# Time mixing: the reciprocal of the denominators moved from VectorE to GpSimd as a power, and the ratio formed one turn later

## The chip, the cores and the metric

The kernel runs on one core of one Trainium2 chip. A core has a TensorE (PE, matrix products), a VectorE (DVE), a ScalarE (ACT), a GpSimd (POOL) and a SyncE (SP) that here only starts transfers. The engines have queues of their own and meet through semaphores.
## The reference, cut to what matters

A small network runs on 32 sequences of 256 tokens with 128 channels. Six blocks follow each other, each on the layer-normalized x: a mixture of experts, attention, the same mixture, an attention with experts, the time mixing below, and the attention with experts again. The change is in time mixing alone:

```
def _L1_attn_ref(xq, ...):
    x = xq
    xx = jnp.pad(x, ((0, 0), (1, 0), (0, 0)))[:, :T]
    k = einsum(x * time_mix_k + xx * (1 - time_mix_k), Wk)
    v = einsum(x * time_mix_v + xx * (1 - time_mix_v), Wv)
    r = einsum(x * time_mix_r + xx * (1 - time_mix_r), Wr)
    sr = jax.nn.sigmoid(r)
    kc = jnp.exp(jnp.minimum(k, RWKV_K_CLAMP)).transpose(0, 2, 1)
    kv = kc * v.transpose(0, 2, 1)
    wkv = dconv(kv)
    wk = dconv(kc) + RWKV_K_EPS
    out = sr * (wkv / wk).transpose(0, 2, 1)
    return jnp.einsum('btc,dc->btd', out, Wo)
```

`dconv` is a causal convolution along time whose weights fall off exponentially, with an own weight (time_first) for the current token. It can be computed as a scan.

## The kernel before, in words

The whole x, 64 tiles of 128 tokens by 128 channels, stays in SBUF as `X`. Each block of the network is a phase with its own queues on every engine, and a barrier stands between phases. Time mixing is the function `rwkv` (tiles of it carry `_r` in the profile). It makes n = 32 turns, one for each sequence of 256 tokens; inside a turn, tiles have channels on the 128 partitions and the 256 tokens along a row.

`slots` writes the same turn for every engine: a body with the parts `prev` (work on sequence t-1), `cur` (t), `nxt` (t+1) and `pre` (t+2). The first turns and the last ones are written out, the middle ones are a loop of two turns each. What runs when on an engine is the order of code in its body; between engines, it is the waits on semaphores that count turns.

- DVE, in order: `pre` normalizes the two tiles of sequence t+2 (xn, L885). `cur` scans the keys (sk, L892), forms kv (L893; it reads PSUM, and PE may then write there again), the denominator den (L895) and scans kv (skv, L896). `nxt` clamps the next keys out of PSUM (kmin, L900). `cur` goes on: epsilon is added to den (L902), the numerator num is formed (L903) and multiplied by 1 + th (L905), then the reciprocal of den (inv, L906) and o = num * 0.5 * inv (L908). `prev` adds the output product of t-1 into X (L912) and takes the statistics for the next normalization (L917). `ch.step` in the text waits until the instruction in it has finished.
- PE: the six projections for t+1 (L820, L821, to pkv and pr), the output product of t-1 from o (L827, to pO) and the transposes of t+2 (L833, to px).
- ACT: tanh of r (th, L852; sigmoid(r) = 0.5 * (1 + tanh(r/2))), exp of kmin (kc, L854), the copy of px to xs (L858).
- POOL has no part in this phase. In the first and third phase it forms `hidl_f` by a subtraction (L370).

Of the kernel before, what the change touches and what calls it, by code (L numbers as in the profile page):

```python
# [10 lines left out]
ALU = mybir.AluOpType  # L11
ACT = mybir.ActivationFunctionType
AX = mybir.AxisListType

P = 128
# [7 lines left out]
def after(eng, sem, count):  # L23

    if isinstance(count, int) and count <= 0:
        return
    eng.wait_ge(sem, count)
# [41 lines left out]
def slots(eng, n, body, ahead=1):  # L69

    turns = max(0, (n - ahead - PEELED) // 2)
    looped = range(PEELED, PEELED + 2 * turns)
    more = (True,) * (ahead - 1)
    for t in range(-ahead, n + 1):
        if t not in looped:
            body(t, t % 2, t > 0, 0 <= t < n, *(0 <= t + k < n for k in range(1, ahead + 1)))
        elif t == PEELED:  # L80
            with eng.Fori(0, turns) as i:
                body(2 * i + PEELED, PEELED % 2, True, True, True, *more)
                body(2 * i + PEELED + 1, 1 - PEELED % 2, True, True, True, *more)
# [677 lines left out]
def rwkv(nc, K, T, seq, name):  # L761
# [6 lines left out]
    n = K.tiles // R  # L768
    CLAMP, KEPS = 60.0, 1e-8
    with ExitStack() as c:  # L770
        sb = lambda nm, s, dt=F32: c.enter_context(nc.sbuf_tensor(f"{nm}_{name}", s, dt))
        ps = lambda nm, s, dt=F32: c.enter_context(nc.psum_tensor(f"{nm}_{name}", s, dt))
        raw = sb("raw", [P, 4, P])
        wT = sb("wT", [P, 4, P])
        mix, omix = sb("mix", [P, 3]), sb("omix", [P, 3])
        tdec, first, decay = sb("tdec", [P, 1]), sb("first", [P, 1]), sb("decay", [P, 1])
# [4 lines left out]
        kmin, kv = sb("kmin", [P, seq]), sb("kv", [P, seq])  # L781
        kc, th, o = ([sb(f"{k}{i}", [P, seq]) for i in range(2)] for k in ("kc", "th", "o"))
        sk, skv = sb("sk", [P, seq + 1]), sb("skv", [P, seq + 1])
        den, num, inv = sb("den", [P, seq]), sb("num", [P, seq]), sb("inv", [P, seq])
        pkv = [ps(f"pkv{i}", [P, 2, seq]) for i in range(2)]
        px, pr, pO, pw = ps("px", [P, seq]), ps("pr", [P, seq]), ps("pO", [P, R, D]), ps("pw", [P, 4, P])
        s = c.enter_context(semaphores(nc, name, (
            "loaded", "w_turned", "w_ready", "setup", "set_chain", "xn_ready", "xn_turned", "xs_ready",
            "w_mixed", "proj_done", "kmin_ready", "kc_ready", "th_ready", "chain", "kv_ready", "o_ready", "out_done",
            "x_written", "turn")))  # L790
        block = c.enter_context(nc.Block())

        @block.sync
        def _(sp):
            for i, w in enumerate(("Wk", "Wv", "Wr", "Wo")):
                sp.dma_start(raw[:, i, :], T[f"L1_attn_{w}"]).then_inc(s["loaded"], 16)
            for i, w in enumerate(("k", "v", "r")):
                sp.dma_start(mix[:, i:i + 1], T[f"L1_attn_time_mix_{w}"].rearrange("a b c -> c (a b)")).then_inc(s["loaded"], 16)
            sp.dma_start(tdec[:], T["L1_attn_time_decay"]).then_inc(s["loaded"], 16)
            sp.dma_start(first[:], T["L1_attn_time_first"]).then_inc(s["loaded"], 16)  # L800
# [37 lines left out]
        @block.scalar  # L838
        def _(act):
            act.wait_ge(s["loaded"], LOADS)  # L840
            act.activation(tdec[:], tdec[:], ACT.Exp).then_inc(s["set_chain"], 1)
            act.wait_ge(s["set_chain"], 1)
            act.activation(decay[:], tdec[:], ACT.Exp, scale=-1.0)
            act.activation(first[:], first[:], ACT.Exp).then_inc(s["setup"], 1)
            act.wait_ge(s["w_turned"], 1)
            act.copy(wT[:], pw[:]).then_inc(s["w_ready"], 1)

            def body(t, par, prev, cur, nxt, pre):
                if nxt:
                    act.wait_ge(s["proj_done"], t + 2)  # L850
                    after(act, s["o_ready"], t)
                    act.activation(th[1 - par][:], pr[:], ACT.Tanh, scale=0.5).then_inc(s["th_ready"], 1)  # L852
                    act.wait_ge(s["kmin_ready"], t + 2)
                    act.activation(kc[1 - par][:], kmin[:], ACT.Exp).then_inc(s["kc_ready"], 1)  # L854
                if pre:
                    act.wait_ge(s["xn_turned"], t + 3)
                    after(act, s["proj_done"], t + 1)
                    act.copy(xs[par][:, 1:seq + 1], px[:]).then_inc(s["xs_ready"], 1)  # L858

            slots(act, n, body, ahead=2)  # L860

        @block.vector
        def _(v):
            for i in range(2):
                v.memset(xs[i][:, 0:1], 0.0)
            v.memset(sk[:, 0:1], 0.0)
            v.memset(skv[:, 0:1], 0.0)
            v.wait_ge(s["loaded"], LOADS)
            v.tensor_scalar(omix[:], mix[:], -1.0, 1.0, ALU.mult, ALU.add)
            v.wait_ge(s["setup"], 1)  # L870
            v.tensor_copy(decays[:], decay[:].to_broadcast([P, seq])).then_inc(s["set_chain"], 1)
            v.wait_ge(s["set_chain"], 2)
            v.wait_ge(s["w_ready"], 1)
            for i in range(3):
                v.tensor_scalar(wnow[:, i, :], wT[:, i, :], mix[:, i:i + 1], None, ALU.mult)
                m = v.tensor_scalar(wbefore[:, i, :], wT[:, i, :], omix[:, i:i + 1], None, ALU.mult)
            m.then_inc(s["w_mixed"], 1)
            ch = Chain(v, s["chain"], 3)

            def body(t, par, prev, cur, nxt, pre):  # L880
                if pre:
                    after(v, s["xn_turned"], t + 2)
                    for j in range(R):
                        i = (t + 2) * R + j
                        m = v.tensor_scalar(xn[:, j, :], K.X[:, i, :], K.mean[:, i, :], K.rstd[:, i, :],  # L885
                                            ALU.subtract, ALU.mult)
                    m.then_inc(s["xn_ready"], 1)
                if cur:
                    ch.begin(t)
                    after(v, s["o_ready"], t)  # L890
                    v.wait_ge(s["kc_ready"], t + 1)
                    v.tensor_tensor_scan(sk[:, 1:seq + 1], decays[:], kc[par][:], 0.0, ALU.mult, ALU.add)  # L892
                    v.tensor_tensor(kv[:], kc[par][:], pkv[par][:, 1, :], ALU.mult).then_inc(s["kv_ready"], 1)  # L893
                    v.wait_ge(s["kv_ready"], t + 1)
                    v.scalar_tensor_tensor(den[:], kc[par][:], first[:], sk[:, 0:seq], ALU.mult, ALU.add)  # L895
                    ch.step(v.tensor_tensor_scan(skv[:, 1:seq + 1], decays[:], kv[:], 0.0, ALU.mult, ALU.add))  # L896
                if nxt:
                    v.wait_ge(s["proj_done"], t + 2)
                    after(v, s["kc_ready"], t + 1)
                    v.tensor_scalar(kmin[:], pkv[1 - par][:, 0, :], CLAMP, None, ALU.min).then_inc(s["kmin_ready"], 1)  # L900
                if cur:
                    v.tensor_scalar(den[:], den[:], KEPS, None, ALU.add)  # L902
                    ch.step(v.scalar_tensor_tensor(num[:], kv[:], first[:], skv[:, 0:seq], ALU.mult, ALU.add))  # L903
                    v.wait_ge(s["th_ready"], t + 1)
                    v.scalar_tensor_tensor(num[:], th[par][:], 1.0, num[:], ALU.add, ALU.mult)  # L905
                    ch.step(v.reciprocal(inv[:], den[:]))  # L906
                    after(v, s["out_done"], t - 1)
                    v.scalar_tensor_tensor(o[par][:], num[:], 0.5, inv[:], ALU.mult, ALU.mult).then_inc(s["o_ready"], 1)  # L908
                    ch.end()
                if prev:  # L910
                    v.wait_ge(s["out_done"], t)
                    v.tensor_tensor(K.X[:, bass.ds((t - 1) * R, R), :], pO[:], K.X[:, bass.ds((t - 1) * R, R), :],  # L912
                                    ALU.add).then_inc(s["x_written"], 1)
                    v.wait_ge(s["x_written"], t)
                    v.sem_inc(s["turn"], 1)
                    for j in range(R):
                        v.bn_stats(K.stats[:, (t - 1) * R + j, :], K.X[:, (t - 1) * R + j, :])  # L917

            slots(v, n, body, ahead=2)

# [946 lines left out]
```

## Time and profile before

| | us |
|---|---|
| median of 3 runs | 4425.52 (4419.38 to 4429.72) |
| the profiled execution | 4420.68 |
| its span | 4418.9 |

The span is what the profiler saw between the first and the last instruction; the execution's own time is a little longer. Time mixing lies between about 2911 and 3170 us of the span. A busy share over the whole kernel mixes phases with different limits, so the share within this stretch is what tells about the phase.

### The profile page before, as it was taken

The page shows a single profiled execution, that of the slowest core. Times are in us where ns is not written, and L with a number is a line of the kernel's source. Part 1 is how long each engine was busy: PE and PEld are TensorE (multiplying, and loading weights), DVE is VectorE, ACT ScalarE, POOL GpSimd, SP SyncE. Part 2 cuts the span into 40 slices and gives each one's busy share as a digit, 9 for nine tenths or more (in the row PEclk, how much of TensorE's full clock was granted, in tenths as well). Part 3 has the DMA queues.
Part 4 walks back from the last instruction along what each step waited for, and adds up shares of the span by engine and source line. Part 5 has one row for each costly group of instructions (what it writes and reads, how often), then busy time and mean ns, then how long its engine had stood idle before and what let it go on. Part 6 is the DMA issues. An engine that isn't in the chain of part 4 may idle for free. (4 is left out here: it accounts for less than half of the span.)

```text
span 4418.9 us, 71735 instructions
## 1 busy us (share of the span) xinstructions
PE 3489.9 (79%) x19883; PEld 2516.8 (57%) x19883; DVE 3247.3 (73%) x8543; ACT 2083.0 (47%) x4005; POOL 1450.0 (33%) x1902
## 2 busy tenths in 40 slices
PE   4999999879999996989898739446488888896490
PEld 3666666556666664666666536234356666665360
DVE  5777777667777776887888656679778888886366
ACT  3555554445555453555555526411145555554262
POOL 2555555014545453222323163200022222233440
PEclk8999999989999997999999859668699999996695
DMA  2000000000000000000000012100000000001112
GB/s 75 1 1 0 0 0 0 1 0 1 1 0 0 0 0 4 1 0 0 0 0 0 20 47 65 54 7 0 4 1 0 0 0 0 0 0 39 57 54 79
DMA packets 72069, 56.85 MB, mean 13 GB/s; under 512 B 10282, under 2 KB 64242, under 8 KB 71922
## 3 DMA queue, kind: packets, MB, share of 16 engines
q1 hardware_dynamic: 60578, 34.58, 3.0%
q0 software_dynamic: 9216, 19.19, 1.2%
q10 hardware_dynamic: 2128, 1.37, 0.1%
q8 instruction: 63, 1.03, 0.1%
q14 instruction: 84, 0.69, 0.1%
HBM read 31.18 MB, written 23.90 MB: 12 GB/s over the span
## 5 line engine op out<-in xcount | busy, mean ns | idle before, releaser
L370 POOL TENSOR_TENSOR hidl_f<-hid_f,hidh_f 128x512 fp32r<-128x512 f32 x512 | 672.5, 1314 | 715.9 <-ACT hidh_f L444 691.4
L486 DVE TENSOR_TENSOR gated_f<-silu_f,pu_f 128x512 f32<-128x512 f32 x512 | 350.1, 684 | 316.4 <-PE pw_f L397 243.8
L444 ACT CAST hidh_f<-hid_f 128x512 fp32r<-128x512 f32 x512 | 317.8, 621 | 405.3 <-DVE hid_f L493 404.8
L1318 DVE TENSOR_REDUCE nmax_g2a<-p_g2a 128x2 f32<-128x512 f32 x512 | 350.2, 685 | 111.7 <-PE p_g2a L1050 107.2
L1318 DVE TENSOR_REDUCE nmax_g1a<-p_g1a 128x2 f32<-128x512 f32 x512 | 350.2, 685 | 111.4 <-PE p_g1a L1050 107.1
L456 ACT ACTIVATE silu_f<-pg_f 128x512 f32<-128x512 f32 x512 | 306.2, 598 | 260.9 <-PE pg_f L381 254.1
L1022 POOL CAST keysD_g1a<-kw_g1a 32x256 fp32r<-32x256 f32 x512 | 214.0, 418 | 575.8 <-DVE kw_g1a L1277 553.3
L1022 POOL CAST keysD_g2a<-kw_g2a 32x256 fp32r<-32x256 f32 x512 | 214.0, 418 | 575.2 <-DVE kw_g2a L1277 552.8
L493 DVE TENSOR_TENSOR hid_f<-gated_f,pw_f 128x512 f32<-128x512 f32 x512 | 351.0, 685 | 31.4 <-DVE X L512 7.9
L1217 ACT ACTIVATE probs_g2a<-p_g2a 128x512 f32<-128x512 f32 x512 | 293.1, 596 | 130.8 <-PE p_g2a L1066 130.3
L1217 ACT ACTIVATE probs_g1a<-p_g1a 128x512 f32<-128x512 f32 x512 | 293.1, 596 | 129.5 <-PE p_g1a L1066 129.0
L379 PE MATMUL po_f<-hidh_f,wdh 128*128 128x512 f32 x512 | 301.4, 589 | 3.1 <-POOL hidl_f L370 3.1
L379 PE MATMUL pg_f<-xTh_f,wgh 128*128 128x512 f32 x512 | 218.9, 428 | 66.3 <-ACT wT_f L468 54.0
L1066 PE MATMUL p_g2a<-qb_g2a,keysD_g2a 128*128 128x256 f32 x1024 | 261.9, 337 | 0.8 <-ACT probs_g2a L1217 0.3
L1066 PE MATMUL p_g1a<-qb_g1a,keysD_g1a 128*128 128x256 f32 x1024 | 261.8, 337 | 0.8 <-ACT probs_g1a L1217 0.3
L379 PE MATMUL pu_f<-xTh_f,wuh 128*128 128x512 f32 x512 | 214.0, 418 | 19.3 <-DVE hid_f L493 19.3
L1050 PE MATMUL p_g1a<-keysD_g1a,qa_g1a 128*128 128x512 f32 x512 | 207.6, 407 | 1.3 <-DVE nmax_g1a L1318 1.3
L1050 PE MATMUL p_g2a<-keysD_g2a,qa_g2a 128*128 128x512 f32 x512 | 207.6, 407 | 1.3 <-DVE nmax_g2a L1318 1.3
L381 PE MATMUL pu_f<-xTh_f,wul 128*128 128x512 f32 x512 | 205.8, 402 | 0.0
L381 PE MATMUL pg_f<-xTh_f,wgl 128*128 128x512 f32 x512 | 205.6, 402 | 0.0
L380 PE MATMUL pg_f<-xTl_f,wgh 128*128 128x512 f32 x512 | 205.1, 401 | 0.0
L380 PE MATMUL pu_f<-xTl_f,wuh 128*128 128x512 f32 x512 | 204.7, 400 | 0.0
(556 smaller groups left out, 8839.9 us busy)
## 6 DMA issues: line engine op xcount, KB each, us to landing
xb_g1e<-moe_sorted SPq DMA_DIRECT2D x72, 66.0 KB, 1.8
xb_g2e<-moe_sorted SPq DMA_DIRECT2D x72, 66.0 KB, 1.8
yg_g1e<-moe_result SPq DMA_DIRECT2D x8, 512.0 KB, 4.1
yg_g2e<-moe_result SPq DMA_DIRECT2D x8, 512.0 KB, 4.0
out_dram<-X SPq DMA_DIRECT2D x1, 4096.0 KB, 15.9
moe_result<-yb_g1e,xb_g1e POOLq DMA_INDIRECT x72, 2.2
moe_result<-yb_g2e,xb_g2e POOLq DMA_INDIRECT x72, 2.2
w_g1e<-in_L_ffn_w_dram SPq DMA_DIRECT2D x1, 1024.0 KB, 6.1
```

What stands on the lines that cost most here:

```text
L370: pool.tensor_tensor(hidl[p % HB][:], hid[p % 2][:], hidh[p % HB][:].bitcast(F32), ALU.subtract).then_inc(s["hidl_ready"], 1)
L379: pe.matmul(to, w[0], x[0][:], start=start, stop=False)
L380: pe.matmul(to, w[0], x[1][:], start=False, stop=False)
L381: return pe.matmul(to, w[1], x[0][:], start=False, stop=stop)
L444: act.copy(hidh[p % HB][:], hid[p % 2][:]).then_inc(s["hidh_ready"], 1)
L486: v.tensor_tensor(gated[p % 2][:], silu[p % 2][:], pu[p % 2][:], ALU.mult).then_inc(s["gated_done"], 1)
L493: v.tensor_tensor(hid[p % 2][:], gated[p % 2][:], pw[p % 2][:], ALU.mult).then_inc(s["hid_done"], 1)
L1022: m = pool.tensor_copy(keysD[par][ROWS * i:ROWS * (i + 1), g, i, :], kw[par][ROWS * i:ROWS * (i + 1), g, :])
L1050: pe.matmul(p1[u % 2][:], qa[par][:, g, r * P:(r + 1) * P], keysD[par][:, g, 2 * pair:2 * pair + 2, :], start=True, stop=True).then_inc(s[ ...
L1066: m = pe.matmul(p2[h % 2][:, kt, :], keysD[par][:, g, i, kt * P:(kt + 1) * P], qb[par][:, g, :], start=True, stop=True)
L1217: act.activation(probs[b % PB][:], p2[b % 2][:], ACT.Exp, scale=SM).then_inc(s["exp_done"], 1)
L1318: v.tensor_reduce(nmax[:, g, r, 2 * pair:2 * pair + 2], p1[u % 2][:], AX.X, ALU.max, negate=True).then_inc(s["nmax_done"], 1)
```

## The change

POOL gets a part in each turn: when den is ready (new semaphore `den_ready`), it computes inv = den to the power -1 against a column of -1 (`ALU.pow`). DVE drops the reciprocal. Its o is formed in the `prev` part of the following turn, ahead of the scan, as num * inv, after waits for `inv_ready` and `num_ready`. den, num and inv get two buffers each, so that a turn's values outlive it. The factor 0.5 goes into the output weights in the setup. DVE's chain has two steps a turn instead of three.

```
-        den, num, inv = sb("den", [P, seq]), sb("num", [P, seq]), sb("inv", [P, seq])
+        den, num, inv = ([sb(f"{k}{i}", [P, seq]) for i in range(2)] for k in ("den", "num", "inv"))
+        minus = sb("minus", [P, 1])
...
+        @block.gpsimd
+        def _(pool):
+            pool.memset(minus[:], -1.0).then_inc(s["pturn"], 1)
+            pool.wait_ge(s["pturn"], 1)
+
+            def body(t, par, prev, cur, nxt, pre):
+                if cur:
+                    pool.wait_ge(s["den_ready"], t + 1)
+                    after(pool, s["o_ready"], t - 1)
+                    pool.sem_inc(s["pturn"], 1)
+                    pool.tensor_tensor(inv[par][:], den[par][:], minus[:].to_broadcast([P, seq]), ALU.pow).then_inc(s["inv_ready"], 1)
+
+            slots(pool, n, body, ahead=2)
...
-            act.copy(wT[:], pw[:]).then_inc(s["w_ready"], 1)
+            act.copy(wT[:, 0:3, :], pw[:, 0:3, :])
+            act.activation(wT[:, 3, :], pw[:, 3, :], ACT.Copy, scale=0.5).then_inc(s["w_ready"], 1)
...
+                if prev:
+                    v.wait_ge(s["inv_ready"], t)
+                    v.wait_ge(s["num_ready"], t)
+                    v.sem_inc(s["turn"], 1)
+                    after(v, s["out_done"], t - 2)
+                    v.tensor_tensor(o[1 - par][:], num[1 - par][:], inv[1 - par][:], ALU.mult).then_inc(s["o_ready"], 1)
                 if cur:
                     ch.begin(t)
-                    after(v, s["o_ready"], t)
                     v.wait_ge(s["kc_ready"], t + 1)
...
                 if cur:
-                    v.tensor_scalar(den[:], den[:], KEPS, None, ALU.add)
-                    ch.step(v.scalar_tensor_tensor(num[:], kv[:], first[:], skv[:, 0:seq], ALU.mult, ALU.add))
+                    v.tensor_scalar(den[par][:], den[par][:], KEPS, None, ALU.add).then_inc(s["den_ready"], 1)
+                    ch.step(v.scalar_tensor_tensor(num[par][:], kv[:], first[:], skv[:, 0:seq], ALU.mult, ALU.add))
                     v.wait_ge(s["th_ready"], t + 1)
-                    v.scalar_tensor_tensor(num[:], th[par][:], 1.0, num[:], ALU.add, ALU.mult)
-                    ch.step(v.reciprocal(inv[:], den[:]))
-                    after(v, s["out_done"], t - 1)
-                    v.scalar_tensor_tensor(o[par][:], num[:], 0.5, inv[:], ALU.mult, ALU.mult).then_inc(s["o_ready"], 1)
+                    v.scalar_tensor_tensor(num[par][:], th[par][:], 1.0, num[par][:], ALU.add, ALU.mult).then_inc(s["num_ready"], 1)
                     ch.end()
```

On DVE, in a written-out turn before the loop, the end of a turn stood like this (columns: line, operation, what is written and read, and the waits; the names of semaphores in brackets are those under which the same hardware semaphores were first taken):

```order
L902 TENSOR_SCALAR den_r<-den_r 128x256
L903 SCALAR_TENSOR_TENSOR num_r<-kv_r,first_r,skv_r 128x256
L905 SCALAR_TENSOR_TENSOR num_r<-th_r,num_r 128x256 [waits cut_load,earlier_set_load]
L906 RECIPROCAL inv_r<-den_r 128x256
L908 SCALAR_TENSOR_TENSOR o_r<-num_r,inv_r 128x256 [waits part_ready_load,earlier_set_load]
L912 TENSOR_TENSOR X<-pO_r,X 128x256 [waits part_ready_load]
```

In the changed kernel the same stretch of DVE, here in the loop, from the epsilon to the addition into X, reads:

```order
L923 TENSOR_SCALAR den_r<-den_r 128x256
L924 SCALAR_TENSOR_TENSOR num_r<-kv_r,first_r,skv_r 128x256
L55 REGISTER_ALU
L926 SCALAR_TENSOR_TENSOR num_r<-th_r,num_r 128x256 [waits cut_load,earlier_set_load]
L930 ISA [waits part_ready_load]
L930 TENSOR_TENSOR X<-pO_r,X 128x256
```

The reciprocal and o are gone from between num and X. The start of a turn on DVE, in the second turn of the loop, is now:

```order
L901 TENSOR_SCALAR xn_r<-X,mean,rstd 128x128
L909 TENSOR_TENSOR o_r<-num_r,inv_r 128x256 [waits x_loaded2_load,x_loaded0_load,part_ready_load]
L913 SCALAR_TENSOR_TENSOR sk_r<-decays_r,kc_r 128x256 [waits moe_loaded_load]
L914 TENSOR_TENSOR kv_r<-kc_r,pkv_r 128x256
L916 SCALAR_TENSOR_TENSOR den_r<-kc_r,first_r,sk_r 128x256 [waits pad_set_load]
```

Here o stands behind the normalization and ahead of the scan of the following turn. On POOL, where this phase had nothing, the changed kernel has:

```order
L796 MEMSET minus_r 128x1
L804 TENSOR_TENSOR inv_r<-den_r,minus_r 128x256 [waits out_read_f1,x_loaded1_load]
L804 TENSOR_TENSOR inv_r<-den_r,minus_r 128x256 [waits x_loaded1_load]
L804 TENSOR_TENSOR inv_r<-den_r,minus_r 128x256 [waits x_loaded1_load,spare_set_load]
L81 UNCONDITIONAL_BRANCH
L81 ISA
L27 REGISTER_ALU [waits x_loaded1_load]
L804 TENSOR_TENSOR inv_r<-den_r,minus_r 128x256 [waits spare_set_load]
```

One power stands there for each turn, and nothing else. The orders of PE and ACT within a turn are as before.

## Rows read from the trace of the kernel before

**Rows 1.** The page's head and the busy time of the engines over the span.

```profile
span 4418.9 us, 71735 instructions
PE 3489.9 (79%) x19883; PEld 2516.8 (57%) x19883; DVE 3247.3 (73%) x8543; ACT 2083.0 (47%) x4005; POOL 1450.0 (33%) x1902
```

**Rows 2.** Windows in time mixing: length, busy (instructions) of PE, PEld, DVE, ACT, POOL; clock.

```profile
2957.00:3015.00 58.00, 35.91 (x139) 28.06 (x137) 53.35 (x117) 8.49 (x24) 0.00 (x0) 0.83 0.00 0
3015.00:3073.00 58.00, 37.63 (x141) 29.07 (x142) 53.14 (x114) 7.43 (x21) 0.00 (x0) 0.82 0.00 0
```

**Rows 3.** Lines L906 and L908: count, min/median/max in ns, first and last start.

```profile
L906 DVE RECIPROCAL inv_r<-den_r x32: 1743/1744/1746, 2933.5 to 3165.0; 128x256 f32<-128x256 f32 x32
L908 DVE SCALAR_TENSOR_TENSOR o_r<-num_r,inv_r x32: 424/424/426, 2935.3 to 3166.8; 128x256 f32<-128x256 f32 x32
```

**Rows 4.** Timeline of DVE over one turn: start, duration (us), instruction, idle before.

```profile
3011.06 0.60 DVE L885 TENSOR_SCALAR xn_r<-X,mean,rstd 128x128 f32 x2 [0.33 <-issue]
...
3011.58 0.69 DVE L892 TENSOR_TENSOR_SCAN sk_r<-decays_r,kc_r 128x256 f32<-128x256 f32 x1
...
3012.18 0.40 DVE L893 TENSOR_TENSOR kv_r<-kc_r,pkv_r 128x256 f32<-128x256 f32 x1
3012.61 0.48 DVE L895 SCALAR_TENSOR_TENSOR den_r<-kc_r,first_r,sk_r 128x256 f32<-128x256 f32 x1
3013.01 0.68 DVE L896 TENSOR_TENSOR_SCAN skv_r<-decays_r,kv_r 128x256 f32<-128x256 f32 x1
3013.73 0.42 DVE L900 TENSOR_SCALAR kmin_r<-pkv_r 128x256 f32<-128x256 f32 x1
3014.07 0.28 DVE L902 TENSOR_SCALAR den_r<-den_r 128x256 f32<-128x256 f32 x1
...
3014.27 0.48 DVE L903 SCALAR_TENSOR_TENSOR num_r<-kv_r,first_r,skv_r 128x256 f32<-128x256 f32 x1
...
3014.78 0.42 DVE L905 SCALAR_TENSOR_TENSOR num_r<-th_r,num_r 128x256 f32<-128x256 f32 x1
...
3015.13 1.74 DVE L906 RECIPROCAL inv_r<-den_r 128x256 f32<-128x256 f32 x1
...
3017.00 0.42 DVE L908 SCALAR_TENSOR_TENSOR o_r<-num_r,inv_r 128x256 f32<-128x256 f32 x1
...
3017.34 0.42 DVE L912 TENSOR_TENSOR X<-pO_r,X 128x256 f32 x1
...
3018.01 0.54 DVE L917 BATCH_NORM_STATS2 stats<-X  x2 [0.24 <-DVE X L912]
```

**Rows 5.** Timeline of PE and ACT over one turn at the lower clock.

```profile
2939.47 1.22 PE L820 MATMUL pkv_r<-xs_r,wnow_r 128*128 128x256 f32 x2 [2.66 <-ACT xs_r L858]
...
2944.74 1.05 PE L827 MATMUL pO_r<-wT_r,o_r 128*128 128x128 f32 x4
...
2945.60 0.42 PE L833 MATMUL px_r<-ident,xn_r 128*128 128x128 f32 x2
...
2946.20 0.35 ACT L858 COPY xs_r<-px_r 128x256 f32<-128x256 f32 x1
```

**Rows 6.** First phase: POOL's subtraction beside DVE, by line and in the timeline.

```profile
L370 POOL TENSOR_TENSOR hidl_f<-hid_f,hidh_f x227: 1267/1290/1623, 74.9 to 697.5; 128x512 fp32r<-128x512 f32 x114
L560 DVE TENSOR_TENSOR rest_f<-w_f,wparts_f x32: 292/1264/1267, 65.8 to 1619.2; 128x128 f32<-128x128 f32 x32
101.00 1.36 POOL L370 TENSOR_TENSOR hidl_f<-hid_f,hidh_f 128x512 fp32r<-128x512 f32 x1 [1.64 <-ACT hidh_f L444]
...
101.25 1.26 DVE L560 TENSOR_TENSOR rest_f<-w_f,wparts_f 128x128 f32<-128x128 f32 x1
...
309.50 0.68 DVE L512 SCALAR_TENSOR_TENSOR X<-ysum_f,X 128x512 f32 x1
...
309.71 1.62 POOL L370 TENSOR_TENSOR hidl_f<-hid_f,hidh_f 128x512 fp32r<-128x512 f32 x1 [0.90 <-ACT hidh_f L444]
...
310.40 0.69 DVE L493 TENSOR_TENSOR hid_f<-gated_f,pw_f 128x512 f32<-128x512 f32 x1 [0.22 <-DVE X L512]
```

More of the change, by code:

```diff
@@ L789, in rwkv @@
             "w_mixed", "proj_done", "kmin_ready", "kc_ready", "th_ready", "chain", "kv_ready", "o_ready", "out_done",
-            "x_written", "turn")))
+            "x_written", "num_ready", "den_ready", "inv_ready", "turn", "pturn")))
         block = c.enter_context(nc.Block())
+        @block.gpsimd
[9 more added lines that the diff above has]
+            slots(pool, n, body, ahead=2)
         @block.sync
@@ L877, in _ @@
             m.then_inc(s["w_mixed"], 1)
-            ch = Chain(v, s["chain"], 3)
+            ch = Chain(v, s["chain"], 2)
             def body(t, par, prev, cur, nxt, pre):
@@ L894, in body @@
                     v.wait_ge(s["kv_ready"], t + 1)
-                    v.scalar_tensor_tensor(den[:], kc[par][:], first[:], sk[:, 0:seq], ALU.mult, ALU.add)
+                    v.scalar_tensor_tensor(den[par][:], kc[par][:], first[:], sk[:, 0:seq], ALU.mult, ALU.add)
                     ch.step(v.tensor_tensor_scan(skv[:, 1:seq + 1], decays[:], kv[:], 0.0, ALU.mult, ALU.add))
```

## The prediction

> **What bounds the kernel now.** The page's first lines say how little of the kernel the change touches: the span is 4418.9 us and the POOL engine (GpSimd) is busy for a third of it [rows 1], but the time-mixing stage is one short piece of that span. The view by windows shows it from inside: in 58 us VectorE (DVE) works 53.1 to 53.4 us, 92%, TensorE (PE) 36 to 38 us, ScalarE (ACT) 7 to 8 us, and POOL nothing at all [rows 2]. So the stage runs at DVE's pace, and POOL is free to be given work.
>
> The rows of the reciprocal's line give the length of a turn: 32 reciprocals start between 2933.5 and 3165.0 us [rows 3], so a turn takes 231.5 / 31 = 7.47 us. The timeline of one turn shows where it goes [rows 4]. DVE's instructions follow each other with almost no gap. From start to start: the two normalizing instructions 0.52, the scan of the keys 0.60, the product kv 0.43, den 0.40, the second scan 0.72, kmin 0.34, den plus epsilon 0.20, num 0.51, num times th 0.35, the reciprocal 1.87 in this turn (1.74 of it the instruction [rows 3]), o 0.34, the addition into X 0.67, the statistics 0.54. The reciprocal is a quarter of the turn, four times any plain instruction on the same 128x256 tile (o: 424 ns [rows 3]).
>
> The other loop of the stage lies on PE and ACT: projections, the output product, the transposes of the next tile, the copy xs, and then the projections again. At the granted clock's lower level (1.2 GHz) it reads 2939.47 to 2946.02 us for PE, then a copy of 0.35 us [rows 5], 6.55 + 0.35 = 6.9 us without ACT's wait between. Granted clock over the stage is 0.82 to 0.83 [rows 2], so the loop is mostly shorter. It is a floor close under 7.47 us at times, and a floor only if DVE gets faster.
>
> **The change, part by part.** Per turn DVE loses the reciprocal: I take 1.8 us, its 1.74 and the small gap behind it. o moves to the start of the next turn and is a plain two-input product in place of one with a scalar; its slot of 0.34 stays as it is. The factor 0.5 moves into the weight copy of the setup, where ACT gets one more short instruction, once. The one-column constant on POOL is set while the setup's loads are under way, also once. Three doubled tiles cost space, not time. Without the power, then, a turn is 7.47 - 1.8 = 5.67 us.
>
> Behind o on DVE's queue stand the scan, kv (which frees PE's next projections), the second scan and kmin (for which ACT waits, and behind that ACT's copy xs, and behind that PE). A late reciprocal value would thus stop all engines. PE's product from o is still in time: o now comes at the turn's start, the product lies behind projections that kmin waits for anyway, and from kmin to the addition into X there are 0.34 + 0.20 + 0.51 + 0.35 = 1.40 us [rows 4] against 1.05 us for the product at the lower clock [rows 5]. No new wait there.
>
> What POOL gets is one power per turn on 128x256, both operands in SBUF. The trace has no power. It has something as important: POOL and DVE do not run freely beside each other. At 101.25 us DVE starts a subtraction with two SBUF operands while POOL's subtraction, started at 101.00, runs to 102.36; DVE's ends at 102.51, after 1.26 us, though the same line takes 292 ns when it is left alone [rows 6]. Its median over the trace is the long value. The other way round, a DVE instruction with two SBUF operands runs from 309.50 to 310.18 and POOL's subtraction, started at 309.71, takes 1.62 us instead of its median 1.29 [rows 6]. Before that subtraction ends, DVE's L493, with one operand in PSUM, runs in its usual 0.69 us [rows 6]: it is not held. So each of the two keeps the other out until it has finished, when DVE reads two SBUF operands.
>
> Place this in the new order. den plus epsilon releases the power when it ends, 0.28 us after its start. By then num has been running since 0.20 [rows 4] and ends at 0.68; the power has been started, finds the operands' path taken, and is the first in line when num ends. num times th, two SBUF operands, is only issued after num has finished. It comes second, and waits for the whole power. This is where I expect the stall: not at o, which finds its value ready long before, but at L926. In [rows 6] POOL's subtraction had been started 0.47 us when its path came free, and was 1.62 - 1.29 = 0.33 us late, so 0.14 us of its start were covered. A power of duration D thus ends at 0.68 - 0.14 + D = 0.54 + D on this scale. The held DVE instruction there ended 0.15 us behind POOL's; with twice the columns I allow up to 0.3. So num times th ends at 0.69 to 0.84 + D, where it ended at 0.71 + 0.42 = 1.13: it costs D less 0.3 to 0.45, taken as 0.35. A turn is 5.67 + D - 0.35 = 5.3 + D, and it breaks even at D = 2.2 us.
>
> Of this lock the Trainium skill says the same (SBUF — State Buffer, on the shared port pair): the pair is an exclusive lock, and whichever starts first has it for its whole instruction. By its words, too, the addition into X with one operand in PSUM would pass. Were it DVE that started first here, the stall would move to o, which is the second rival below.
>
> **The price of the power.** From below: POOL's subtraction takes 1.29 us on 512 columns [rows 6], so half of it, 0.65 us, for 256. From above no row bounds it. The nearest: on DVE a reciprocal takes a slot of 1.8 where o takes 0.34, 5.3 times a plain one [rows 4]. The same factor on POOL's 0.65 gives 3.4 us. A power is a logarithm, a product and an exponential, more than a reciprocal; two reciprocals' worth would be 6.9 us, three and a half 12. I take the middle of one and two, 5.1 us. The sum: 5.3 + 5.1 = 10.4 us a turn, 2.9 more than now, times 32 turns = +94 us on the profiled execution's 4420.7, so 4515; the median of the runs lies 5 us above that execution, hence **4520**.
>
> The Trainium skill's GPSIMD Engine Reference (§ 3.1) puts a two-input operation at about 2.6 cycles per element and code that branches on its data at about 12, at 1.2 GHz; by the latter, as an estimate, the power would take 2.6 us, a turn 7.9 and the kernel 14 us more than now. No row here shows POOL at such work.
>
> **Rivals.**
> - *The power is cheap.* The lock holds but D stays under 2.2, down to 0.65. Then a turn is 5.95 us, 1.5 less than now, -48 us: 4377. PE's 6.9 us at the lower clock would take a part of that back. For it: the bound from the plain subtraction. Against: POOL would have to make a power for little over three times a subtraction. It decides at D = 2.2. Chance 0.12, all faster; within the no-change band (2.2 give or take 0.28) 0.04.
> - *The power lies beside DVE after all*, because num times th gets in first or a power doesn't hold the path. Then POOL has the addition into X, statistics and normalization for itself, 0.67 + 0.54 + 0.52 = 1.7 us [rows 4] (2.6 if nothing holds), and what is longer shows as DVE's wait at o. D = 5.1 would make the turn 5.67 + 5.1 - 1.7 = 9.1 us, +52 us: 4477. Break-even is 3.5 us. For it: operations with a PSUM operand do pass. Against: num is in time to make POOL wait, and POOL then is first. Chance 0.13: 0.05 faster, 0.01 the same, 0.07 slower.
> - *The power is far dearer*, over 12 us: 17.3 us a turn and more, +315 us: over 4740. Chance 0.09.
>
> My own case, the power held against num times th and D between 2.5 and 12 us, has 0.62.
>
> **The numbers.** A measurement of this kernel can tell 0.2%, about 9 us, from no change, 0.28 us a turn. Faster 0.12 + 0.05 = 0.17; the same 0.04 + 0.01 = 0.05; slower 0.62 + 0.07 + 0.09 = 0.78. The range reaches from 4380, nearly the power at a subtraction's price, to 4740 (D near 12 us). It is wide since one unknown, D, counts 32 times. The likeliest case's own range is 4435 to 4740.
>
> **What would show it.** In the profile after: POOL has 32 instructions more, each of duration D. DVE's L926 takes its 0.42 us plus most of D instead of 0.42, and ends 0.15 to 0.3 us behind POOL's power in every turn; o (L909) has no wait. Distance between powers 5.3 + D. If instead L926 is short and idle time stands in front of o, released by POOL, the second rival holds. If the distance falls under 7.47 us, the price is what I have wrong. PE's granted clock in the stage should drop under 0.82, as PE has the same work in a longer turn; that costs nothing, since PE isn't waited for. Nothing outside 2911 to 3170 us should move. What would make the prediction wrong above all is D: each microsecond of it is 32 us of the result.

## The result, and the profile after

The changed kernel takes **5618.36 us** (median of 4 runs, 5612.41 to 5620.71) against 4424.09 us (4 runs, 4419.38 to 4429.72): the ratio is 1.2697, with a 95% interval of 1.2675 to 1.2719. It is 1194 us slower, where the forecast was 96 us with an end at 315 us. The direction was right, the size by a factor of twelve too small.

Part 1 of the page after shows POOL's new work. PE has the same number of instructions as in [rows 1] and is busy 56 us longer with them; ACT has one short instruction more, DVE 32 fewer:

```profile
span 5615.1 us, 71806 instructions
PE 3545.8 (63%) x19883; PEld 2552.6 (45%) x19883; DVE 3201.2 (57%) x8511; ACT 2083.6 (37%) x4006; POOL 2766.2 (49%) x1935
```

POOL is busy 1316 us longer. Two windows of time mixing after, with the columns of [rows 2], say where: POOL works 92% of the time, and DVE, which worked 92%, now works 12 to 13%.

```profile
3015.00:3500.00 485.00, 72.72 (x198) 53.83 (x198) 61.70 (x154) 11.67 (x33) 445.60 (x12) 0.54 0.00 0
3500.00:4000.00 500.00, 73.02 (x198) 53.99 (x198) 61.74 (x154) 11.67 (x33) 460.46 (x12) 0.54 0.00 0
```

The rows by line (as in [rows 3]) give the power, num times th, and o; the lines under them are waits from the view of this stretch (who waited for whom, us in total, times, longest):

```profile
L804 POOL TENSOR_TENSOR inv_r<-den_r,minus_r x32: 41115/41116/41237, 2936.0 to 4321.5; 128x256 f32<-128x256 f32 x32
...
L926 DVE SCALAR_TENSOR_TENSOR num_r<-th_r,num_r x32: 718/720/730, 2936.3 to 4321.7; 128x256 f32<-128x256 f32 x32
...
L909 DVE TENSOR_TENSOR o_r<-num_r,inv_r x32: 424/425/426, 2977.4 to 4362.8; 128x256 f32<-128x256 f32 x32
```

```profile
ACT th_r L868 <- DVE o_r L909: 1247.0, 30, 41.6
DVE o_r L909 <- POOL inv_r L804: 1238.6, 32, 39.9
PE pO_r L842 <- DVE o_r L909: 1182.2, 32, 43.4
...
POOL inv_r L804 <- DVE den_r L923: 110.5, 31, 3.6
```

A power takes 41.12 us, 24 times the reciprocal that it replaces. A turn, from the first and last start, is (4321.5 - 2936.0) / 31 = 44.69 us, 37.22 more than before; times 32 that is 1191 of the 1194 us. The wait stands in front of o, 1239 us in total, and everything else waits behind it. num times th, at which I had put the wait, takes 0.72 us, only 0.30 more than its 0.42 in [rows 4].

The timeline of one turn after (as [rows 4], with POOL) shows the chain:

```profile
3472.51 41.12 POOL L804 TENSOR_TENSOR inv_r<-den_r,minus_r 128x256 f32<-128x256 f32 x1 [3.56 <-DVE den_r L923]
3513.88 0.43 DVE L909 TENSOR_TENSOR o_r<-num_r,inv_r 128x256 f32<-128x256 f32 x1 [38.47 <-POOL inv_r L804]
3514.22 0.68 DVE L913 TENSOR_TENSOR_SCAN sk_r<-decays_r,kc_r 128x256 f32<-128x256 f32 x1
...
3516.72 0.28 DVE L923 TENSOR_SCALAR den_r<-den_r 128x256 f32<-128x256 f32 x1
...
3516.91 0.48 DVE L924 SCALAR_TENSOR_TENSOR num_r<-kv_r,first_r,skv_r 128x256 f32<-128x256 f32 x1
...
3517.26 41.12 POOL L804 TENSOR_TENSOR inv_r<-den_r,minus_r 128x256 f32<-128x256 f32 x1 [3.63 <-DVE den_r L923]
3517.43 0.72 DVE L926 SCALAR_TENSOR_TENSOR num_r<-th_r,num_r 128x256 f32<-128x256 f32 x1
...
3518.07 0.41 DVE L930 TENSOR_TENSOR X<-pO_r,X 128x256 f32 x1
...
3518.73 0.54 DVE L935 BATCH_NORM_STATS2 stats<-X  x2 [0.25 <-DVE X L930]
...
3519.32 0.60 DVE L901 TENSOR_SCALAR xn_r<-X,mean,rstd 128x128 f32 x2
```

The reader is to see two things. The power ends at 3513.63, and only then o goes, then the scan, and den, from 3516.72 to 3517.00, releases the next power, which starts at 3517.26. That is 41.12 us on POOL and then 3.6 us, of which DVE works 3.12 and the two handovers (power to o, den to power) take 0.25 and 0.26: all in a row, none of it side by side. And the instruction beside the power's start is held briefly, then DVE runs on freely, from 3518.07 to 3519.92, and stops at o.

### The profile page after: what moved, and what is told of

It reads as the page before. It is cut to its first block and busy times, and to the rows that moved or that the text cites. A ratio compares the mean times of both kernels' runs of the same rounds, so it can differ in the third digit from the quotient of the medians.

```text
span 5615.1 us, 71806 instructions
## 1 busy us (share of the span) xinstructions
PE 3545.8 (63%) x19883; PEld 2552.6 (45%) x19883; DVE 3201.2 (57%) x8511; ACT 2083.6 (37%) x4006; POOL 2766.2 (49%) x1935
## 5 line engine op out<-in xcount | busy, mean ns | idle before, releaser
L804 POOL TENSOR_TENSOR inv_r<-den_r,minus_r 128x256 f32<-128x256 f32 x32 | 1316.1, 41128 | 131.5 <-DVE den_r L923 110.5
L842 PE MATMUL pO_r<-wT_r,o_r 128*128 128x128 f32 x128 | 39.1, 461 | 1182.2 <-DVE o_r L909 1182.2
L909 DVE TENSOR_TENSOR o_r<-num_r,inv_r 128x256 f32<-128x256 f32 x32 | 13.6, 425 | 1238.6 <-POOL inv_r L804 1238.6
L842 PEld LDWEIGHTS pO_r<-wT_r,o_r 128*128 128x128 f32 x128 | 29.7, 322 | 1198.2 <-DVE o_r L909 717.9
L868 ACT ACTIVATE th_r<-pr_r 128x256 f32<-128x256 f32 x32 | 12.3, 383 | 1255.4 <-DVE o_r L909 1247.0
```

What stands on the lines that cost most here:

```text
L804: pool.tensor_tensor(inv[par][:], den[par][:], minus[:].to_broadcast([P, seq]), ALU.pow).then_inc(s["inv_ready"], 1)
```

## The experiments

Two theories stood at the start. **A**: the power's price lies in the operation, so much for each column, and the stall is its length plus DVE's way from o to the next denominator. **B**: the price comes from the surroundings, a cost for each instruction or contention with DVE over SBUF.

### The power by itself

The kernel before gets a phase of its own ahead of time mixing. Columns 0, 1 and 2 of `expo` hold the exponents -1, 2 and 0.5; `base` is 1.7 throughout.

```
+            def op(i, rows, cols, e, alu):
+                return pool.tensor_tensor(res[0:rows, i, 0:cols], base[0:rows, 0:cols],
+                                          expo[0:rows, e:e + 1].to_broadcast([rows, cols]), alu)
+            op(0, P, 256, 0, ALU.mult)
+            op(1, P, 256, 0, ALU.pow)
+            op(2, P, 256, 1, ALU.pow)
+            op(3, P, 256, 2, ALU.pow)
+            op(4, P, 128, 0, ALU.pow)
+            op(5, P, 32, 0, ALU.pow)
+            op(6, 16, 128, 0, ALU.pow)
+            op(7, 1, 128, 0, ALU.pow).then_inc(s["go"], 1)
+            pool.wait_ge(s["dve"], 5)
+            op(8, P, 256, 0, ALU.pow).then_inc(s["done"], 1)
...
+            for i in range(120):
+                v.tensor_tensor(sums[:], a[:], b[:], ALU.add).then_inc(s["dve"], 1)
+                v.wait_ge(s["dve"], i + 1)
```

> The kernel before, with a phase put in ahead of time mixing in which GpSimd runs alone, on a constant 1.7: one product on 128x256, then powers on 128x256 with exponents -1, 2 and 0.5, then with -1 on 128x128, 128x32, 16x128 and 1x128; last a power on 128x256 beside 120 additions of VectorE with two SBUF operands (128x256, each waits for the one before). Theory A, the price is per column and belongs to the operation: product about 0.65 to 0.8 us, power 41.1 us for every exponent, 20.6 us on 128 columns, 5.1 us on 32; 16 partitions cost what 128 do. If the lanes of a GpSimd core are worked one by one, 1 partition costs a sixteenth of 16. Theory B, it is a price per instruction or comes from contention in the kernel: the power alone is well under 41.1 us, or 128 and 32 columns cost about what 256 do. On the path of the operands: by the prediction's lock one addition of VectorE lasts some 41 us; by the rival (the power takes its path only to read and to write) no addition is held over about 1 us and GpSimd's power stays at 41.1 us.

POOL's timeline, in the order of the code:

```profile
2916.86 0.61 POOL L778 TENSOR_TENSOR res_pb<-base_pb,expo_pb 128x256 f32<-128x256 f32 x1
2917.43 41.16 POOL L778 TENSOR_TENSOR res_pb<-base_pb,expo_pb 128x256 f32<-128x256 f32 x1
2958.58 41.11 POOL L778 TENSOR_TENSOR res_pb<-base_pb,expo_pb 128x256 f32<-128x256 f32 x1
2999.67 41.11 POOL L778 TENSOR_TENSOR res_pb<-base_pb,expo_pb 128x256 f32<-128x256 f32 x1
3040.75 20.71 POOL L778 TENSOR_TENSOR res_pb<-base_pb,expo_pb 128x128 f32<-128x128 f32 x1
3061.44 5.41 POOL L778 TENSOR_TENSOR res_pb<-base_pb,expo_pb 128x32 f32<-128x32 f32 x1
3066.82 20.72 POOL L778 TENSOR_TENSOR res_pb<-base_pb,expo_pb 16x128 f32<-16x128 f32 x1
3087.51 20.71 POOL L778 TENSOR_TENSOR res_pb<-base_pb,expo_pb 1x128 f32<-1x128 f32 x1
3110.67 41.37 POOL L778 TENSOR_TENSOR res_pb<-base_pb,expo_pb 128x256 f32<-128x256 f32 x1 [2.45 <-DVE sums_pb L799]
```

The product takes 0.61 us, a power on the same tile 67 times that. The exponents -1, 2 and 0.5 cost the same, and so do a constant here and the real denominators in the changed kernel. From 32 to 128 columns there are 15.3 us, from 128 to 256 there are 20.4: both are 159.4 ns a column, over a fixed 0.3 us. The number of partitions doesn't matter: 1, 16 and 128 take the same 20.7 us on 128 columns. Theory A's price holds, and B falls. (32 columns were put at 5.1 us and took 5.41: the fixed part.)

The 120 additions of DVE beside the last power, by line, and two of them from the timeline, one at the power's start and one later:

```profile
L799 DVE TENSOR_TENSOR sums_pb<-a_pb,b_pb x120: 424/426/718, 3108.3 to 3163.4; 128x256 f32<-128x256 f32 x120
...
3111.09 0.72 DVE L799 TENSOR_TENSOR sums_pb<-a_pb,b_pb 128x256 f32<-128x256 f32 x1
...
3115.51 0.43 DVE L799 TENSOR_TENSOR sums_pb<-a_pb,b_pb 128x256 f32<-128x256 f32 x1
```

One addition out of 120 is held, by 0.29 us, at the power's start; over the rest of the 41 us DVE reads two SBUF operands as if it were alone. The power started while an addition was running, and is itself 0.26 us longer than alone (41.37 against 41.11). So the lock that I had read off POOL's subtraction in [rows 6] does not last for the instruction, in the case of the power.

### The power on half the columns

```
-                    pool.tensor_tensor(inv[par][:], den[par][:], minus[:].to_broadcast([P, seq]), ALU.pow).then_inc(s["inv_ready"], 1)
+                    pool.tensor_tensor(inv[par][:, 0:P], den[par][:, 0:P], minus[:].to_broadcast([P, P]), ALU.pow).then_inc(s["inv_ready"], 1)
...
-                    v.scalar_tensor_tensor(num[par][:], th[par][:], 1.0, num[par][:], ALU.add, ALU.mult).then_inc(s["num_ready"], 1)
+                    v.scalar_tensor_tensor(num[par][:], th[par][:], 1.0, num[par][:], ALU.add, ALU.mult)
+                    v.reciprocal(inv[par][:, P:seq], den[par][:, P:seq]).then_inc(s["num_ready"], 1)
```

> The changed kernel with the power on the first 128 columns only; VectorE makes the reciprocal of the other 128 behind the numerator. Theory A, per column: power 20.6 us, a turn 20.6 + 3.54 = 24.1 us, so 5618 - 32 * 20.5 = 4960 us. Theory B, per instruction: power near 41 us and the time near 5618 us.

Measured 4968.81 us against 4423.44 (ratio 1.1231, 1.1210 to 1.1251).

```profile
L804 POOL TENSOR_TENSOR inv_r<-den_r,minus_r x32: 20715/20716/20838, 2936.8 to 3690.3; 128x128 f32<-128x128 f32 x32
```

The power is halved, a turn is 753.5 / 31 = 24.31 us, again 3.6 more than the power. This is theory A within 0.2 us a turn; DVE's extra half reciprocal is hidden.

The run also shows the hold of num times th beside a power of half the columns:

```profile
L926 DVE SCALAR_TENSOR_TENSOR num_r<-th_r,num_r x32: 503/507/516, 2937.1 to 3690.6; 128x256 f32<-128x256 f32 x32
```

It takes 0.51 us and not 0.72 as beside the power on 256 columns, so it is held 0.09 us in place of 0.30. The hold shrinks with the columns that GpSimd reads.

### A product in the power's place

`ALU.pow` becomes `ALU.mult`. It leaves the ratio out: inv is minus the denominator.

> The changed kernel with a product in place of the power (it computes minus the denominator, so the ratio is left out): all of the new order and waits, with a cheap GpSimd instruction. Theory A, the new order is sound and only the power's price is wrong: product 0.65 to 0.8 us, nothing waits for it at o, a turn 5.7 to 6.1 us (TensorE's loop allows 6.9 at its lower clock), so 4424 - 32 * (1.4 to 1.8) = 4367 to 4380 us. Rival, the new order costs by itself (one more wait at a turn's start, o ahead of the scan): a turn near 7.5 us or more and 4424 us or more.

Measured 4379.86 us against 4423.44, ratio 0.9901 (0.9886 to 0.9916): faster by 44 us.

```profile
L804 POOL TENSOR_TENSOR inv_r<-den_r,minus_r x32: 612/613/693, 2937.0 to 3121.5; 128x256 f32<-128x256 f32 x32
...
L926 DVE SCALAR_TENSOR_TENSOR num_r<-th_r,num_r x32: 716/720/729, 2937.3 to 3121.7; 128x256 f32<-128x256 f32 x32
```

A turn is 5.95 us. The new order is sound, and a GpSimd instruction that is short enough does give what the change was after. It also shows how the lock misled me: my formula 5.3 + D gives 5.91 us here, right to 0.04. num times th is held for 0.30 us, exactly as by the power of 41.1 us on the same 256 columns, and longer than by the power of 20.7 us on 128 columns (0.09). So the hold goes with the columns of GpSimd's tile and not with the length of its instruction. That it is the time in which GpSimd reads its operands fits all three, but no run shows the reading itself. For an instruction of 0.61 us, "held until it has finished" and "held for its reading" come out nearly the same; the row could not tell them apart, and I took it to 41 us.

### The order alone, without GpSimd

GpSimd's block goes, and the reciprocal is back on VectorE.

```
-                    v.wait_ge(s["inv_ready"], t)
                     v.wait_ge(s["num_ready"], t)
...
-                    v.scalar_tensor_tensor(num[par][:], th[par][:], 1.0, num[par][:], ALU.add, ALU.mult).then_inc(s["num_ready"], 1)
+                    v.scalar_tensor_tensor(num[par][:], th[par][:], 1.0, num[par][:], ALU.add, ALU.mult)
+                    v.reciprocal(inv[par][:], den[par][:]).then_inc(s["num_ready"], 1)
```

> The changed kernel without GpSimd's part: the reciprocal is back on VectorE, behind the numerator, while o stays a turn later and the tiles doubled. Theory A: a turn as before, 7.4 to 7.5 us, 4424 us within 0.2%. Rival, the move of o costs or gives something of its own: a difference over 9 us. If the register work for o's waits is hidden in the reciprocal no longer, up to 0.1 us a turn, +3 us.

4418.28 us against 4423.44, ratio 0.9987 (0.9978 to 0.9996). The move of o is worth 5 us: the interval leaves out no change, but barely, and it is less than the 0.2% that the prediction counted as no change.

```profile
L912 DVE RECIPROCAL inv_r<-den_r x32: 1743/1744/1746, 2936.7 to 3161.4; 128x256 f32<-128x256 f32 x32
...
3023.16 1.74 DVE L912 RECIPROCAL inv_r<-den_r 128x256 f32<-128x256 f32 x1
3024.82 0.36 DVE L916 TENSOR_TENSOR X<-pO_r,X 128x256 f32 x1
```

A turn is (3161.4 - 2936.7) / 31 = 7.25 us, where 7.4 to 7.5 was forecast. In the kernel before, o followed a finished reciprocal after 1.78 to 1.87 us; here X, which doesn't need it, starts 1.66 us after the reciprocal's start. These 0.12 to 0.21 us are about the 0.22 that a turn lost, which fits a saving at the chain's third step, where o had to wait for a finished reciprocal.

### o behind the next denominator

```
                     v.scalar_tensor_tensor(num[par][:], th[par][:], 1.0, num[par][:], ALU.add, ALU.mult).then_inc(s["num_ready"], 1)
                     ch.end()
+                if prev:
+                    v.wait_ge(s["inv_ready"], t)
+                    v.wait_ge(s["num_ready"], t)
...
+                    v.tensor_tensor(o[1 - par][:], num[1 - par][:], inv[1 - par][:], ALU.mult).then_inc(s["o_ready"], 1)
```

> The changed kernel with o (and its waits) moved from ahead of the scan to behind num times th, so that VectorE forms the next denominator before it waits for the power. Theory A, a turn of the changed kernel is the power's 41.1 us plus the 3.5 us of VectorE from o to the next denominator, in a row: with the order changed the powers follow each other at 41.2 to 41.5 us and the time is 5618 - 32 * (3.2 to 3.4) = 5509 to 5516 us. Rival, GpSimd's gap has another cause (its own dispatch, its waits): powers stay 44.6 us apart, 5618 us.

Measured 5503.6 us against the changed kernel's 5618.4 (to the kernel before, 1.2438, 1.2415 to 1.2461).

```profile
L804 POOL TENSOR_TENSOR inv_r<-den_r,minus_r x32: 41105/41106/41238, 2930.3 to 4204.0; 128x256 f32<-128x256 f32 x32
...
3546.96 0.62 DVE L927 TENSOR_TENSOR o_r<-num_r,inv_r 128x256 f32<-128x256 f32 x1 [32.26 <-POOL inv_r L804]
```

Powers start 41.09 us apart, with POOL never idle, and the 3.6 us in a row are gone: 32 * 3.6 = 115 us, as measured, and a little more than the 102 to 109 us forecast. GpSimd has no gap of its own between powers. And where o now stands beside the next power's start, it is o that is held: 0.62 us here, 0.65 in the median of the 32, instead of 0.43.

### ScalarE in GpSimd's place, and a version that beats both

ScalarE was idle for over 85% of the stage [rows 2]. With 1 + tanh(r/2) = 2 / (1 + exp(-r)), the whole ratio is num / (den * (1 + exp(-r))), and its reciprocal exp(-ln(.)).

```
-                    act.activation(th[1 - par][:], pr[:], ACT.Tanh, scale=0.5).then_inc(s["th_ready"], 1)
+                    act.activation(th[1 - par][:], pr[:], ACT.Exp, scale=-1.0).then_inc(s["th_ready"], 1)
...
+                if cur:
+                    act.wait_ge(s["den_ready"], t + 1)
+                    after(act, s["o_ready"], t - 1)
+                    act.activation(lg[:], den[par][:], ACT.Ln).then_inc(s["lg_ready"], 1)
+                    act.wait_ge(s["lg_ready"], t + 1)
+                    act.activation(inv[par][:], lg[:], ACT.Exp, scale=-1.0).then_inc(s["inv_ready"], 1)
...
+                    v.scalar_tensor_tensor(den[par][:], th[par][:], 1.0, den[par][:], ALU.add, ALU.mult).then_inc(s["den_ready"], 1)
+                    v.scalar_tensor_tensor(num[par][:], kv[:], first[:], skv[:, 0:seq], ALU.mult, ALU.add).then_inc(s["num_ready"], 1)
```

> The reciprocal on ScalarE instead of GpSimd: 1 + tanh becomes 1 + exp(-r), VectorE multiplies it into the denominator, ScalarE makes exp(-ln(.)), o a turn later as in the change. The tables come in automatically: two table loads in each turn. A table load was 1.28 us in the kernel before, so ScalarE's share from kmin to the reciprocal is 1.9 + 2.6 = 4.5 us, against 3.1 us that VectorE has until o: o waits 1.4 us, a turn near 7.1 us, 4424 - 32 * 0.4 = 4412 us. Rival, the loads lie beside other work: a turn 5.7 us and 4367 us.

4417.6 us against 4423.21, ratio 0.9983 (0.9974 to 0.9993); 4412 was forecast, so half of the gain. One turn of ScalarE:

```profile
3024.20 1.28 ACT L864 ACT_TABLE_LOAD   x1
3025.50 0.42 ACT L864 ACTIVATE lg_r<-den_r 128x256 f32<-128x256 f32 x1
3025.93 1.28 ACT L866 ACT_TABLE_LOAD   x1
3027.23 0.42 ACT L866 ACTIVATE inv_r<-lg_r 128x256 f32<-128x256 f32 x1
```

Two table loads make the reciprocal late; o waits 49.7 us in 32 times, 1.55 each, and a turn is 7.25 us (7.1 forecast). The next run loads one table that has both functions, once, at the phase's start:

```
+            act.preload_act_table_set("natural_log_exp_and_others")
```

> As the run before it, with one table that holds exp and ln loaded at the phase's start, so no load in a turn (and one more later, for tanh). Theory A, VectorE's order without the reciprocal is worth 1.8 us a turn once nothing on GpSimd holds its operands: a turn 5.65 to 5.7 us, against 5.95 with the product on GpSimd, so 4380 - 32 * 0.28 = 4371 us, and o waits for nothing. Rival, TensorE's loop takes over at its lower clock: a turn up to 6.9 us and up to 4406 us.

4367.97 us against 4423.21, ratio 0.9874 (0.9859 to 0.9889). The last one moves more of VectorE's work to ScalarE, the normalizing of x and the epsilon; its edit against the run before it:

```
+                if pre:
...
+                        m = act.activation(xn[:, j, :], K.X[:, i, :], ACT.Identity, bias=nmr[:, i, :], scale=K.rstd[:, i, :])
...
-                    ch.step(v.tensor_scalar(den[par][:], den[par][:], KEPS, None, ALU.add))
...
-                    act.activation(lg[:], den[par][:], ACT.Ln).then_inc(s["lg_ready"], 1)
+                    act.activation(lg[:], den[par][:], ACT.Ln, bias=keps[:]).then_inc(s["lg_ready"], 1)
```

> As the run before it, and ScalarE also normalizes x (0.52 us a turn off VectorE) and adds epsilon as the logarithm's bias (0.20 us off VectorE; it is added after the product with 1 + exp(-r) here). Theory A: VectorE's turn falls to about 4.95 us; TensorE's loop is 4.2 us at the higher clock and 6.9 at the lower, so a turn 5.0 to 6.0 us and 4349 to 4380 us. Rival: TensorE and ScalarE bound it already in the run before, and it gives under 9 us more than that.

**4344.76 us** against 4423.21, ratio 0.9821 (0.9807 to 0.9834), 78 us under the kernel before, and below the 4349 to 4380 us of the forecast. The same window of both, first the run with one table, then this one (columns as in [rows 2]):

```profile
3015.00:3073.00 58.00, 40.41 (x180) 33.03 (x180) 52.23 (x141) 18.86 (x50) 0.00 (x0) 0.91 0.00 0
```

```profile
3015.00:3073.00 58.00, 40.03 (x206) 33.63 (x205) 50.72 (x128) 31.60 (x83) 0.00 (x0) 1.00 0.00 0
```

and o of the one and of the other, whose starts give turns of 177.1 / 31 = 5.71 us and 153.4 / 31 = 4.95 us:

```profile
L902 DVE TENSOR_TENSOR o_r<-num_r,inv_r x32: 406/420/427, 2937.6 to 3114.7; 128x256 f32<-128x256 f32 x32
```

```profile
L909 DVE TENSOR_TENSOR o_r<-num_r,inv_r x32: 405/424/426, 2933.1 to 3086.5; 128x256 f32<-128x256 f32 x32
```

VectorE still sets the pace at 87% to 90% busy: o waited for ScalarE 0.2 us in all in the one run and 1.0 us in the other, and the turns are those forecast from VectorE's instructions (5.65 to 5.7 and 4.95 us). TensorE's loop, put at up to 6.9 us at the lower clock, did not take over; its granted clock was higher with the shorter turns, 0.91 and 1.00.

## Why the prediction was wrong

- **The bound and the worth of the reciprocal were right.** The stage ran at VectorE's pace; a turn without the reciprocal was put at 5.67 us and is 5.71 with nothing on GpSimd (there with the reciprocal's work on ScalarE), and 5.95 with the product, 0.30 of it the hold.
- **The step that failed is "the price of the power"**, the term D = 5.1 us, bounded at 12. It is 41.1 us. I scaled a DVE ratio (a reciprocal is 5.3 times a plain instruction) onto POOL, and said myself that no row bounds it from above; the range then had to treat 12 us as an end, and it was none; the rival "far dearer, over 12 us", which is what came on this term, had 0.09. The ratio did not carry over: a reciprocal costs 6.8 ns a column on VectorE, about four plain instructions, and a power 159.4 on GpSimd, 67 products of 2.4.
- **The place of the stall was wrong too.** I put it at num times th, held for the power's whole length. It is held for 0.30 us, whether the instruction on GpSimd takes 0.61 or 41 us, and the wait is at o: the second rival's place, to which I gave 0.13. What failed here is the reading of [rows 6], that each engine keeps the other out until it has finished. The second rival let the power lie beside 1.7 us of DVE's work, or 2.6 if nothing is held, which makes a turn D + 3.97 or D + 3.07. In the timeline DVE works beside the power for 2.66 us (3517.26 to 3519.92); the turn is D + 3.57, as the two handovers of 0.25 and 0.26 us, which no formula of mine had, come on top. No case of mine had both the price over 12 us and the wait at o. With the measured D the predicted formula gives 5.3 + 41.1 = 46.4 us a turn against 44.69, so the place is a small part of the miss and the price nearly all of it.
- An estimate from the turns with D = 20.7 and 41.1 us, D + 3.6, puts the break-even with 7.47 us at D of about 3.9 us; the prediction had it at 2.2. No run has such a D.
- **The Trainium skill** (SBUF — State Buffer, on the shared port pair) says that whichever starts first has the pair for its whole instruction. The product fits that; the power does not: of 120 additions with two SBUF operands one was held, for 0.29 us. The measurement decides: here the hold was as long as a product's on the same tile, not as the instruction, and shorter on half the columns.
- The Trainium skill's GPSIMD Engine Reference (§ 3.1) has code that branches on its data at about 12 cycles an element, by which, as an estimate, the power was 2.6 us; it took 41.1. At the 1.2 GHz of that section, 159.4 ns are 191 cycles a column. Its 2.6 cycles for a two-input operation make an estimate of 0.55 us for 256 columns, and the plain product took 0.61, fixed part and all.
- **The rest held.** Nothing outside of the stage moved by more than about 3 us (37.22 * 32 = 1191 of 1194 us), DVE's addition into X waited for PE's product from o only once, for 1.3 us, in the last turn, and PE's granted clock fell (0.54 in the stage after, so mostly the lower level; 0.82 to 0.83 before) and cost nothing. That the lower clock costs nothing is seen in the waits after: PE waits 1182 us for o.

## What to carry to other kernels

An operation that no row shows has no upper end that can be got by scaling another engine's ratio: say so, put real weight on ten times the guess, and measure it once by itself before a loop is built around it. Ask of work moved to a slower engine what it takes per column against the length of a turn, and whether what releases it stands behind what waits for it: here the two were in a row, 3.6 us a turn, and setting o behind the next denominator took these away. When one engine bounds a stage, look first for the idle one that has the function as a table (ScalarE: two instructions of 0.42 us for the reciprocal that costs 1.74 on VectorE and 41 on GpSimd), and see that one table holds all functions of the loop.

## What the hardware showed that I had not expected

- GpSimd's power: 159.4 ns a column plus 0.3 us, the same for exponents -1, 2 and 0.5 and for 1, 16 or 128 partitions.
- It holds a VectorE instruction with two SBUF operands for about 0.3 us at its start only, as a product on the same tile does; a power on half the columns holds it for 0.09 us.
- Two table loads of 1.28 us in each turn took back nearly all that the logarithm gave: 4417.6 against 4368.0 us.
- TensorE's granted clock in windows of the stage was 0.54 with turns of 44.69 us, 0.82 to 0.83 with 7.47, 0.79 to 0.80 with 7.25 (two table loads), 0.86 to 0.91 with 5.95, 0.91 with 5.71 and 1.00 with 4.95, on the same work in each turn. The floor of 6.9 us that I had put under the turn from the lower clock did not hold: three of these turns are below it.
